# Expert slots of one column of 128 rows beside slots of two columns, in a loop of six slots

**Profiler page.** One profiled execution on the slowest core, in us unless ns is written; L12 is line 12 of the kernel. 1 busy time (PEld: TensorE's weight loads), 2 busy tenths in 40 slices (PEclk: granted clock), 3 DMA queues, 4 the chain that ended last, 5 costly groups with the idle time before them and its releaser, 6 DMA issues.

```text
span 416.7 us, 7799 instructions
## 1 busy us (share of the span) xinstructions
PE 357.3 (86%) x2608; PEld 324.3 (78%) x2608; DVE 295.0 (71%) x491; ACT 272.7 (65%) x467; POOL 161.5 (39%) x118
## 2 busy tenths in 40 slices
PE   1584155899999999999999999999999995399886
PEld 1473155799999999999999999999999995133332
DVE  5786835766676777666767776677777671799994
ACT  2686042889777788887777788877777661434621
POOL 1346012505664444566544445665444413000000
PEclk9999555899999999999999999999999999589899
DMA  8713248817765556677655556776555300913111
GB/s 291 266 50 102 59 195 254 322 31 253 252 226 194 182 200 203 218 252 251 222 158 204 203 182 241 248 251 203 193 189 191 114 10 5 294 31 125 50 50 50
DMA packets 49917, 73.08 MB, mean 175 GB/s; under 512 B 3693, under 2 KB 41071, under 8 KB 49776
## 3 DMA queue, kind: packets, MB, share of 16 engines
q1 hardware_dynamic: 45056, 62.13, 44.4%
q0 software_dynamic: 4512, 10.50, 7.4%
q10 hardware_dynamic: 336, 0.29, 0.2%
HBM read 64.52 MB, written 10.22 MB: 179 GB/s over the span
## 4 chain that ended last, share of the span: by engine, by line
PE 74%; DVE 15%; issue 3%; DMA 3%; ACT 2%; POOL 2%; SPq 0%; POOLq 0%; DVEq 0%; ACTq 0%
PE psum L800 33%; PE psum L821 32%; PE psum L852 3%; PE psum L780 2%; PE psum L768 1%; DMA t_y<-y_rows 1%; POOL rs L647 1%; DVE st L921 1%; DMA x_sb<-in_x_dram 1%; DVE t_f L1178 1%; DVE t_b0f L1223 1%; DVE t_pf L1230 1%; DVE t_cols L1236 1%; DVE t_kept L1212 1%; DVE t_a0f L1228 1%
## 5 line engine op out<-in xcount | busy, mean ns | idle before, releaser
L659 POOL DMA_INDIRECT gathered<-h_rows,src_cur x48 | 94.7, 1972 | 135.3 <-DVE src_cur L1067 109.5
L800 PE MATMUL psum<-slot_h,w_split 128*128 128x256 f32 x1104 | 140.2, 288 | 3.9 <-DVE slot_h L1081 3.9
L800 PEld LDWEIGHTS psum<-slot_h,w_split 128*128 128x128 f32 x1104 | 137.9, 197 | 4.4 <-issue 4.4
L821 PE MATMUL psum<-w_split,hid 128*128 128x256 f32 x1104 | 137.9, 285 | 0.0
L821 PEld LDWEIGHTS psum<-w_split,hid 128*128 128x128 f32 x1104 | 133.7, 192 | 0.1
L522 ACT ACTIVATE relu<-psum,b_cur 128x256 f32<-128x256 f32 x184 | 77.1, 470 | 52.9 <-PE psum L800 45.8
L1086 DVE TENSOR_TENSOR hid<-relu,hid 128x512 fp32r<-128x512 f32 x92 | 61.4, 688 | 40.3 <-ACT hid L530 31.3
L1076 DVE TENSOR_TENSOR w_split<-raw_b,w_split 128x2048 fp32r<-128x2048 f32 x23 | 52.7, 2293 | 21.3 <-ACT w_split L507 21.3
L671 POOL DMA_INDIRECT y_rows<-y_sb,dst_cur x46 | 49.3, 1072 | 29.7 <-issue 22.0
L1071 DVE TENSOR_TENSOR w_split<-raw_a,w_split 128x2048 fp32r<-128x2048 f32 x23 | 52.5, 2282 | 8.0 <-DMA gathered<-h_rows,src_cur 7.1
L530 ACT ACTIVATE hid<-relu 128x512 fp32r<-128x512 f32 x92 | 55.6, 634 | 0.0
(11 more groups left out here) (148 smaller groups left out, 287.3 us busy)
## 6 DMA issues: line engine op xcount, KB each, us to landing
raw_a<-in_L_cond_exp_w_dram SPq DMA_DIRECT2D x23, 1024.0 KB
raw_b<-in_L_cond_exp_w_dram SPq DMA_DIRECT2D x23, 1024.0 KB
t_y<-y_rows SPq DMA_DIRECT2D x6, 512.0 KB, 5.1
x_sb<-in_x_dram SPq DMA_DIRECT2D x4, 512.0 KB, 6.7
h_rows<-h_tok SPq DMA_DIRECT2D x16, 128.0 KB, 2.2
out_dram<-t_out SPq DMA_DIRECT2D x3, 512.0 KB, 3.0
b_all<-in_L_cond_exp_b_dram SPq DMA_DIRECT2D x1, 1024.0 KB, 9.8
t_y<-y_rows SPq DMA_DIRECT2D x4, 256.0 KB, 3.9
```

What stands on the lines that cost most here:

```text
L659: pool.indirect_dma_start(out=gathered[:, par, t, :], out_offset=None, in_=h_rows, in_offset=bass.IndirectOffsetOnAxis(ap=src_cur[:, par, ...
L800: last = pe.matmul(banks[bank][:, ST * (blk % 2):ST * (blk % 2) + ST], w_split[:, 0, par, w, at:at + P], slot_h[:, par, h, k, :], start=(n ...
L821: last = pe.matmul(banks[bank][:, D * t:D * t + D], hid[:, par, h, blk, P * t:P * t + P], w_split[:, 1, par, w, D * blk:D * blk + D], star ...
```

**Starting point.**

- measured time: 419.19 us (417.29 to 419.54)
- profiled execution, its own time: 418.56 us
- its span in the trace: 416.7 us
- mean granted TensorE clock: 0.939 of full
- busy TensorE / VectorE / ScalarE / GpSimd: 86% / 71% / 65% / 39%
- DMA: 73.08 MB, mean 175 GB/s

**Task.**

```python
# stage one, N = 2048 tokens, D = 256, E = 8 experts, FF = 1024, TOPK = 2
h = styled layernorm of x                       # (N, D)
gates, idx = top_k(softmax(h @ router_w), 2)    # two experts a token
gates = gates / gates.sum(-1, keepdims=True)
hid  = relu(einsum('nd,edf->nef', h, exp_w1) + exp_b1)
eout = einsum('nef,efd->ned', hid, exp_w2) + exp_b2
x1 = x + sum over the two chosen experts of gate * eout
# stage two: x1 + dt * (advection and diffusion stencil of x1), then max(., 0)
```

**Patch.** Each expert's rows fill as many whole pairs of columns (256 rows) as they can, and an odd column of 128 rows goes into a slot of its own. There are 16 pair slots and 7 single slots, every third slot a single one. The 23 slots and their loads of weights stay; the columns of rows fall from 46 to 39. In a single slot layer 1 has its 48 matmuls at 128 columns, layer 2 has 24 matmuls, and there are 2 transposes, one gather and one scatter; the relu, the copies and the subtractions for the rows are half as wide. The loops have six slots a round (pair, pair, single, twice) for three rounds, with four slots ahead of them and one behind. The router's arithmetic finds the places in two kinds of slots.

```diff
 ST = 256
 TB = ST // P
-NS = N * TOPK // ST + E - 1
-NC = NS * TB
+ROWS = N * TOPK // P
+NC = ROWS + E - 1
+PAIRS, SINGLES = ROWS // TB, E - 1
+NS = PAIRS + SINGLES
 BANKS = FB // 2
...
+def width(s):
+    return 1 if s % 3 == 2 else TB
+
+
+def first_col(s):
+    return ROWS + s // 3 if s % 3 == 2 else 2 * (2 * (s // 3) + s % 3)
+
+
+def cols_of_parity(s):
+    return sum(width(n) for n in range(s % 2, s + 1, 2))
...
+    lead = np.array([first_col(s) for s in range(NS)])
+    c[:, C_SLOT:C_SLOT + NS * E] = np.repeat(lead // TB, E)
+    c[:, C_SLOT + NS * E:C_SLOT + 2 * NS * E] = np.repeat(np.where(lead < ROWS, E, NC - 1 - lead), E)
...
+        TURNS = 6
+        FIRST, ROUNDS = 4, 3
+        assert NS == FIRST + TURNS * ROUNDS + 1
+
+        def at_slot(k, m):
+            return k if m is None else TURNS * m + (k - TURNS)
+
+        def landed(k, m):
+            return 16 * (k // 2 + 1) if m is None else 8 * TURNS * m + 16 * (k // 2 + 1) - 8 * TURNS
+
+        def moved(k, m):
+            per = 16 * cols_of_parity(TURNS - 1)
+            return 16 * cols_of_parity(k) if m is None else per * m + 16 * cols_of_parity(k) - per
+
+        def column(k, m):
+            per = first_col(k + TURNS) - first_col(k)
+            return first_col(k) if m is None else per * m + first_col(k) - per
...
+            def relus(k, m, bank):
+                s, par, n = at_slot(k, m), k % 2, P * width(k)
                 act.wait_ge(l1_done, BANKS * s + bank + 1)
-                if not first:
+                if k >= 1:
                     act.wait_ge(hid_lo, BANKS * (s - 1) + bank + 1)
                 for i in range(2):
                     blk = 2 * bank + i
-                    last = act.activation(relu[:, bank, i, :], banks[bank][:, ST * i:ST * i + ST],
+                    last = act.activation(relu[:, bank, i, 0:n], banks[bank][:, ST * i:ST * i + n],
                                           ACT.Relu, bias=b1_cur[:, par, blk:blk + 1])
                 last.then_inc(relu_ok, 1)
...
+            def gather(k, m):
+                s, par = at_slot(k, m), k % 2
                 pool.wait_ge(src_ok, s + 1)
-                if ring:
+                if k >= 2:
                     pool.wait_ge(tr_done, s - 1)
                 pool.sem_inc(pool_go, 1)
-                for t in range(TB):
+                for t in range(width(k)):
...
+            def turn(k, m):
+                s, par = at_slot(k, m), k % 2
+                bank = 7 if k == 1 else 6
+                pe.wait_ge(rows_in[par], moved(k, m))
+                if k >= 2:
                     pe.wait_ge(h_hi, s)
                     pe.wait_ge(h_lo, s)
-                for k in range(KD):
-                    for t in range(TB):
-                        last = pe.transpose(banks[bank][:, ST * k + P * t:ST * k + P * t + P],
-                                            gathered[:, par, t, P * k:P * k + P], ident)
+                for d in range(KD):
+                    for t in range(width(k)):
+                        last = pe.transpose(banks[bank][:, ST * d + P * t:ST * d + P * t + P],
+                                            gathered[:, par, t, P * d:P * d + P], ident)
                 last.then_inc(tr_done, 1)
...
+            def layer1(j, m):
+                s, par, rows = at_slot(j, m), j % 2, P * width(j)
                 pe.wait_ge(w1_hi, s + 1)
                 pe.wait_ge(w1_lo, s + 1)
                 pe.wait_ge(h_hi, s + 1)
                 pe.wait_ge(h_lo, s + 1)
                 for blk in range(FB):
                     bank = blk // 2
-                    if blk % 2 == 0 and not first:
+                    if blk % 2 == 0 and j >= 1:
                         pe.wait_ge(relu_ok, BANKS * s + bank - 3)
                     n = 0
                     for k in range(KD):
                         for w, h in PARTS:
                             at = (k * FB + blk) * P
-                            last = pe.matmul(banks[bank][:, ST * (blk % 2):ST * (blk % 2) + ST],
-                                             w_split[:, 0, par, w, at:at + P], slot_h[:, par, h, k, :],
+                            last = pe.matmul(banks[bank][:, ST * (blk % 2):ST * (blk % 2) + rows],
+                                             w_split[:, 0, par, w, at:at + P], slot_h[:, par, h, k, 0:rows],
                                              start=(n == 0), stop=(n == 3 * KD - 1))
                             n += 1
                     if blk % 2:
                         last.then_inc(l1_done, 1)
...
+            def layer2(k, m, halves=False):
+                s, par = at_slot(k, m), k % 2
                 pe.wait_ge(w2_hi, s + 1)
                 pe.wait_ge(w2_lo, s + 1)
                 pe.wait_ge(hid_lo, BANKS * (s + 1))
-                if ring:
+                if k >= 2:
                     pe.wait_ge(y_ok, s - 1)
-                for t in range(TB):
+                for t in range(width(k)):
...
-            with pe.Fori(1, LOOP.stop) as m:
-
-                layer1(2 * m + 1, 1)
-                turn(2 * m + 2, 0, 32 * m + 64)
-                layer2(2 * m, 0, True)
-                layer1(2 * m + 2, 0)
-                turn(2 * m + 3, 1, 32 * m + 64)
-                layer2(2 * m + 1, 1, True)
-            layer2(NS - 1, 0, True, halves=True)
+            def step(k, m):
+                layer1(k + 1, m)
+                turn(k + 2, m)
+                layer2(k, m)
+
+            turn(0, None)
+            layer1(0, None)
+            turn(1, None)
+            for k in range(FIRST):
+                step(k, None)
+            with pe.Fori(1, ROUNDS + 1) as m:
+                for k in range(FIRST, FIRST + TURNS):
+                    step(k, m)
+            layer2(NS - 1, None, halves=True)
...
-            link(dve.tensor_scalar(cnt_i[:, :], banks[3][:, 0:E], float(ST - 1), None, ALU.add))
-            link(dve.tensor_scalar(tl_i[:, :], cnt_i[:, :], ST.bit_length() - 1, None, ALU.arith_shift_right))
-            link(dve.tensor_copy(tl_f[:, :], tl_i[:, :]))
-            link(dve.tensor_tensor_scan(t_end[:, :], ones8[:, :], tl_f[:, :], 0.0, ALU.mult, ALU.add))
-            link(dve.tensor_tensor(t_off[:, :], t_end[:, :], tl_f[:, :], ALU.subtract))
-
-
-            chained(dve.tensor_tensor(e_cmp[:, :, :],
-                                      t_off[0:1, :].rearrange("p (a e) -> p a e", a=1).broadcast_to([1, NS, E]),
-                                      cst[0:1, C_SLOT:C_SLOT + NS * E].rearrange("p (s e) -> p s e", e=E), ALU.is_le))
-            link(dve.tensor_scalar(base[:, :], t_off[:, :], float(ST), None, ALU.mult))
-            chained(dve.tensor_reduce(e_sum[:, :], e_cmp[:, :, :], AX_X, ALU.add))
-            link(dve.tensor_tensor(pos[:, :, :], banks[2][:, 0:NJ * E].rearrange("p (j e) -> p j e", e=E),
-                                   base[:, :].rearrange("p (a e) -> p a e", a=1).broadcast_to([P, NJ, E]), ALU.add))
+            link(dve.tensor_scalar(cnt_i[:, :], banks[3][:, 0:E], float(P - 1), None, ALU.add))
+            chained(dve.tensor_scalar(tl_i[:, 0, :], cnt_i[:, :], ST.bit_length() - 1, None, ALU.arith_shift_right))
+            link(dve.tensor_scalar(tl_i[:, 1, :], cnt_i[:, :], P.bit_length() - 1, 1, ALU.arith_shift_right,
+                                   ALU.bitwise_and))
+            link(dve.tensor_copy(tl_f[:, :, :], tl_i[:, :, :]))
+            chained(dve.tensor_tensor_scan(t_end[:, 0, :], ones8[:, :], tl_f[:, 0, :], 0.0, ALU.mult, ALU.add))
+            link(dve.tensor_tensor_scan(t_end[:, 1, :], ones8[:, :], tl_f[:, 1, :], 0.0, ALU.mult, ALU.add))
+            link(dve.tensor_tensor(t_off[:, :, :], t_end[:, :, :], tl_f[:, :, :], ALU.subtract))
+
+
+            chained(dve.tensor_tensor(e_cmp[:, :, :, :],
+                                      t_off[0:1, :, :].rearrange("p c (a e) -> p c a e", a=1
+                                                                 ).broadcast_to([1, 2, NS, E]),
+                                      cst[0:1, C_SLOT:C_SLOT + 2 * NS * E].rearrange("p (c s e) -> p c s e", c=2, e=E),
+                                      ALU.is_le))
+            chained(dve.tensor_scalar(base[:, :], t_off[:, 0, :], float(ST), None, ALU.mult))
+            link(dve.tensor_scalar(room[:, :], tl_f[:, 0, :], float(ST), None, ALU.mult))
+            chained(dve.tensor_tensor(e_cmp[:, 0, :, :], e_cmp[:, 0, :, :], e_cmp[:, 1, :, :], ALU.mult))
+
+            rank_e = banks[2][:, 0:NJ * E].rearrange("p (j e) -> p j e", e=E)
+
+            def by_token(v):
+                return v.rearrange("p (a e) -> p a e", a=1).broadcast_to([P, NJ, E])
+
+            chained(dve.tensor_scalar(jump[:, :], t_end[:, 0, :], -float(ST), float(P * (NC - 1)), ALU.mult, ALU.add))
+            link(dve.tensor_tensor(late[:, :, :], rank_e, by_token(room[:, :]), ALU.is_ge))
+            chained(dve.tensor_reduce(e_sum[:, :], e_cmp[:, 0, :, :], AX_X, ALU.add))
```

(207 more changed lines are left out.)

35 lines of the change are left out of this document (3 added, 32 removed).

**Effect.** The edit saved 5.3% of the run time.

The changed kernel took 396.46 us (median of 4 runs, 394.32 to 397.81), the kernel before 419.36 us (4 runs beside it); the ratio is 0.947 with a 95% interval of 0.9444 to 0.9497. The profiled execution had 395.92 us and a span of 393.8 us, 22.9 us under the 416.7 us of before.

A forecast was written before the change was run, and what follows sets the result against it. TensorE was taken to bound the slots. From 419 us, 32 us saved over seven single slots (4.5 us each), plus 7 us of new waits and 1.5 us of router, gave 395.5 us, range 383 to 427.

The forecast's parts named there:

- What bounds the slots: In the slots, TensorE is full at the full clock; all 23 slots and their weight splits remain, only row work goes.
- Layer 2 and the transposes: In each single slot, layer 2 loses 24 matmuls, 2.9 us, and the transposes lose 0.2 us.
- Layer 1 at 128 columns: In each single slot, 48 matmuls at the transposes' rate of 0.090 us save 1.4 us.
- New waits for ScalarE and VectorE, 7 us: In the slots, TensorE newly waits for both engines, about 1 us a round of three, 7 us in all.
- ScalarE as the next limit: If 128-column matmuls go in half of 0.120 us, ScalarE binds and the kernel takes near 388 us.
- The router, 1.5 us: Ahead of the slots, some eight more short dependent operations of 0.2 us add 1.5 us.
- The slower side: In layer 1 of single slots, narrow fp32r falls to plain f32 rate, about 430 us; chance a little under a quarter.

**Why the prediction was right in its time and wrong in two of its terms.**

The main cause of the gain is the 168 matmuls that layer 2 no longer has: 7 single slots with 24 matmuls fewer, at 0.12 us each 20.2 us, on an engine that was full. With those matmuls alone put back, and all other work left narrow, the kernel took 415.73 us against 396.46 us: 19.3 of the 22.9 us gained are gone.

- **What bounds the slots.** The prediction said TensorE, and that only the work on rows goes. Right: the three slots of a round took 32.34 us with TensorE busy in all of it, and the slots got 24.7 us shorter, against 24.9 us that the savings of TensorE add up to. (It also read TensorE as full at the full clock from the eighth slice of the page on; the eighth reads 8 in both lines, and the ninth is the first full one. No sum rests on it.)
- **Layer 2 and the transposes.** Predicted to save 2.9 and 0.2 us a single slot, measured at 2.87 and 0.23. Right.
- **Layer 1 at 128 columns.** The prediction took its rate from the nearest row, the transposes at 0.090 us, and counted 1.4 us a single slot. The matmuls took 0.111 us, against 0.120 at 256 columns, so the slot saved 0.46 us. Over seven slots the term was 6.9 us too large. The step that failed is taking the rate from the transposes, which have the same shape but load faster: the record of one load is 140 ns for a transpose and 192 ns for an fp32r weight. All points to the load of the weights as what holds these matmuls: with 64 moving columns they still took 0.110 us at full clock, and with 64 stationary columns 0.060, where the record of the load fell from 192 to 135 ns. The Trainium skill, in "TensorE: Matmul & The Clock Gate", section "LDWEIGHTS (loading the stationary operand)", has a load take its number of columns divided by 1.2, in nanoseconds; by that I estimate 107 ns for 128 columns and 53 for 64. The measured 111 and 60 ns agree but for 4 to 7 ns. The 90 ns of a transpose are below it, and there the measurement decides. The same page of the Trainium skill, section "Back-to-back issue gap", has about 81 ns for a sustained pair of load and matmul of 128 columns; this fp32r pair took 111 ns, and here the measurement decides.
- **New waits for ScalarE and VectorE, 7 us.** They did not come: behind the first slots TensorE waited for 0.2 us. The step that failed is ScalarE's load in a round of three slots, which the prediction built up by adding mean durations and put at about 31 us, as long as TensorE's round. Records on ScalarE overlap: a split that starts at 133.20 us and takes 1.93 has its next record start at 135.00. The profile's windows had ScalarE busy for 28.5 of 35.5 us before, and for 26.4 of 32.3 after. With ScalarE and VectorE at full width in the single slots the load rose to 28.6 of 32.3 us and the kernel took 396.41 us, the same time. The 1 us a round that was put on top had no row behind it. TensorE's round was also longer than forecast, 32.3 us against about 31, since layer 1 saved less.
- **ScalarE as the next limit.** The prediction had it bind, and the time near 388 us, if the matmuls of 128 columns went in half of 0.120 us. With 64 stationary columns in layer 1 of the single slots, which leaves out half of their hidden units, they went in 0.060 us, and the one execution took 387.29 us with 5.3 us of new waits of TensorE. The number is near, but the load of ScalarE is not what shows: between 100 and 290 us it was busy for 156.9 us there, less than the 164.8 us of the kernel with ScalarE and VectorE at full width, which had no such waits. ScalarE itself stood waiting for weights from memory for 34.3 us (24.0 in the changed kernel), and their transfer is 23.8% of the chain that ended last between 100 and 310 us. So the loads of weights, with the splits that empty their buffers, come next; this is read from the chain and was not tested.
- **The router, 1.5 us.** The longer chain of operations cost 1.8 us up to the table of columns (`oh_col`; 3.84 us before, 5.64 after), but what followed it got 1.0 us shorter with 39 columns in place of 46, which the prediction left out, and 0.8 us were left.
- **The slower side.** The way to a slower time was that an fp32r matmul of 128 columns falls back to the rate of plain f32, which by the prediction's estimate is 0.215 us a matmul and about 430 us for the kernel. That estimate rests on 3.44 us for eight records of 512 columns; the length in the row is 3.60 us, and 3.44 is the distance to the next start (395.71 us). The matmul took 0.111 us, so that way is refuted for these shapes.

The time came out within 1 us of the forecast by luck, because the two misses cancel: a gain of 6.9 us too much, and 7 us of waits that were not there. With the right terms the sum is 419.2 - 24.9 + 0.8 = 395.1 us.

**What to carry to other kernels.**

Where TensorE is full, count instructions before columns: taking a matmul of 256 columns away saved 0.12 us, halving its moving side saved 0.01 us. With 128 fp32r weight columns to load, a matmul took 0.11 us with 128 and with 64 moving columns alike. When part of a tile is empty, put the side that shrinks where it removes whole matmuls, as layer 2 did with rows as the stationary side; layer 1, with weights as the stationary side, kept all 48. Take an engine's load from busy time in a window and not from a sum of mean durations, which here came to 31 us where 26.4 were busy. And do not read the next limit from busy shares alone: TensorE began to wait in the kernel where ScalarE was less busy, and only the chain of waits led to the loads of weights.

**What was not expected of the hardware.**

Fewer moving columns cost time. Layer 1 at 64 columns in every third slot, which leaves out half of those slots' rows, was no faster itself (5.28 us against 5.31), and the granted clock fell behind it, in one slot to a mean of 0.80 over the 7.05 us of layer 2 that followed, with TensorE never idle; the two levels are 1.2 and 2.4 GHz, so it spent part of that stretch at the lower one. The kernel took 410.86 us (409.29 to 412.95) against 396.46 us. The same showed behind all seven single slots, and behind six of seven in an earlier execution of 408.95 us. At 128 columns no such fall shows: the granted clock reads 1.00 in the rounds of the changed kernel, and also with 128 moving and 64 stationary columns, where the matmuls of layer 1 went in 0.060 us. The Trainium skill, in "TensorE: Matmul & The Clock Gate", section "What's actually happening", tells that how busy the engine has been recently sets its clock; in these runs a stream of matmuls without a gap was not enough to keep it. Why the clock fell stays open, and no width between 64 and 128 columns was run.
